# Six idle matmuls ahead of the first transpose and six behind it, in place of three and thirteen

### What is the reference?

```python
x = _layernorm(x + _L0_attn_ref(x, ...))                  # one head, rotary q and k
x = _layernorm(x + _L0_xattn_ref(x, ctx_1024, ctx_1024, mask, ...))   # 16 heads over the context
x = _layernorm(x + _L0_ffn_ref(x, ...))                   # one-head attention, then 8 experts of width 512, softmax gates
x = _layernorm(x + _L1_attn_ref(x, ...))                  # 16 heads, local band
x = _layernorm(x + _L1_xattn_ref(x, ctx_1024, ...))       # 16 heads over the context, gelu
x = _layernorm(x + _L1_ffn_ref(x, ...))                   # 8 experts of width 256, top-2 gates

# the part at the start, on which the change acts
q = hidden_states @ Wq.T + bq
k = hidden_states @ Wk.T + bk
v = hidden_states @ Wv.T + bv
q = q * t + rotate_every_two(q) * t
k = k * t + rotate_every_two(k) * t
out = softmax(einsum('bsh,bth->bst', q, k) / sqrt(64)) @ v
```

### Which lines change?

The opening idle matmuls go from three to six, and the idle matmuls between real steps are counted anew; 97 in the string become 95. The real steps are the same and in the same order.

```diff
-WARM = 3
+WARM = 6
 TENSOR = (
-    "0fffffffffffff00cd1f0fff0cd1f0c01001ffff1fff0dfff00f0w00w10f1fff1ff0ww0010w0wwwww01100g111010010000001001100100010010001"
-    "h00000001100111110110110111111011010001011011111f01110ffffff0f1fff10100f01ff11f1100ff10fffff1ffffffffffffffff1fff1fff01f"
-    "00g111f1100fffffffffff101000fffff000101h1011110111111110101")
+    "0ffffff00cd1ff0fff0cd1fff0c01001fff1ffff0dff00f0w0ff0wf10f1fff1ff0ww0010w0wwwww01100g111010010000001001100100010010001h0"
+    "0000001100111110110110111111011010001011011111f01110ffffff0f1fff10100f01ff11f1100ff10ffffff1ffffffffffffffff1fff1fff01f0"
+    "0g111f1100fffffffffff101000ffff000101h1011110111111110101")
```

### What did one profiled run look like?

One profiled execution on the slowest core, in us unless ns is written; L12 is line 12 of the kernel. 1 busy time (PEld: TensorE's weight loads), 2 busy tenths in 40 slices (PEclk: granted clock), 3 DMA queues, 4 the chain that ended last, 5 costly groups with the idle time before them and its releaser, 6 DMA issues.

```text
span 119.3 us, 3495 instructions; the slowest of 8 cores (118.8 to 119.4 us)
## 1 busy us (share of the span) xinstructions
PE 109.9 (92%) x1314; PEld 89.7 (75%) x1314; DVE 83.0 (70%) x286; ACT 60.3 (51%) x164; POOL 52.9 (44%) x89
## 2 busy tenths in 40 slices
PE   4799999999999999999999999899998999999940
PEld 0586756765799988998799986587675987899930
DVE  0229989934937664655692748985769788899991
ACT  4002332541058657977866854666579773423400
POOL 8200499999507879786924790310300103000012
PEclk9999999999999999999999999999999999999999
DMA  3999999999920000000000000000000000000001
GB/s 98 211 224 317 316 345 348 310 335 352 357 102 0 8 3 0 5 0 5 0 0 5 0 0 8 0 0 5 0 3 0 5 0 0 5 0 3 5 0 44
DMA packets 2481, 10.21 MB, mean 86 GB/s; under 512 B 408, under 2 KB 1056, under 8 KB 1568
## 3 DMA queue, kind: packets, MB, share of 16 engines
q1 hardware_dynamic: 2464, 9.98, 26.5%
HBM read 9.84 MB, written 0.13 MB: 84 GB/s over the span
## 4 chain that ended last, share of the span: by engine, by line
PE 64%; DVE 22%; issue 4%; ACT 4%; DMA 3%; POOLq 1%; POOL 0%; DVEq 0%
PE bank L404 8%; PE bank L648 7%; PE bank L407 5%; PE bank L415 5%; PE bank L409 5%; PE bank L408 5%; PE bank L547 5%; DVE probs L970 3%; DVE mx L968 3%; PE bank L697 3%; PE bank L419 3%; DVE ys L1026 3%; PE bank L530 3%; DMA head<-in_head 3%; PE bank L447 2%
## 5 line engine op out<-in xcount | busy, mean ns | idle before, releaser
L1196 POOL TENSOR_TENSOR wmix<-wmix 128x512 f16<-128x512 f32 (+1 forms) x24 | 23.8, 996 | 5.0 <-ACT wmix L862 4.1
L407 PE MATMUL bank<-x,wmix 128*128 128x128 f16 x128 | 23.7, 219 | 0.0
L409 PE MATMUL bank<-x,wmix 128*128 128x128 f16 x128 | 23.7, 219 | 0.0
L408 PE MATMUL bank<-x,wmix 128*128 128x128 f16 x128 | 23.7, 219 | 0.0
L1214 POOL TENSOR_TENSOR rstd<-ve,half 128x1 f32<-128x1 f32 x8 | 4.6, 575 | 35.8 <-DVE ve L884 35.8
L415 PE MATMUL bank<-idle 128*128 128x256 f16 x97 | 16.5, 294 | 0.0
L1210 POOL TENSOR_TENSOR h<-h 128x256 f16<-128x256 f32 x16 | 10.7, 672 | 12.9 <-ACT h L811 12.8
L407 PEld LDWEIGHTS bank<-x,wmix 128*128 128x128 f16 x128 | 12.7, 99 | 0.6 <-DVE x L1014 0.2
L408 PEld LDWEIGHTS bank<-x,wmix 128*128 128x128 f16 x128 | 12.5, 98 | 0.3
L409 PEld LDWEIGHTS bank<-x,wmix 128*128 128x128 f16 x128 | 12.5, 98 | 0.0
L415 PEld LDWEIGHTS bank<-idle 128*128 128x128 f16 x97 | 10.1, 107 | 2.8 <-issue 1.3
(11 more groups left out here) (194 smaller groups left out, 249.4 us busy)
## 6 DMA issues: line engine op xcount, KB each, us to landing
wmix<-in_wmix SPq DMA_DIRECT2D x7, 1024.0 KB, 15.9
watt<-in_watt SPq DMA_DIRECT2D x1, 900.0 KB, 18.9
watt<-in_watt SPq DMA_DIRECT2D x1, 584.0 KB, 7.1
watt<-in_watt SPq DMA_DIRECT2D x2, 256.0 KB, 3.5
head<-in_head SPq DMA_DIRECT2D x1, 192.0 KB, 3.0
cs<-in_ctx SPq DMA_DIRECT2D x1, 128.0 KB, 4.3
out<-head SPq DMA_DIRECT2D x2, 64.0 KB, 1.5
head<-in_head SPq DMA_DIRECT2D x1, 93.5 KB, 4.2
```

What stands on the lines that cost most here:

```text
L407: mm(out, left(0), right(0), start=first, stop=False, skip_group_check=check)
L408: mm(out, left(0), right(1), start=False, stop=False, skip_group_check=check)
L409: return mm(out, left(1), right(0), start=False, stop=last, skip_group_check=check)
L1196: g.tensor_tensor(wmix[:, 1, at], wmix32[:, at], wmix[:, 0, at], ALU.subtract).then_inc(*lo_by_pool.done(n))
```

### What were the times without the change?

| | before |
|---|---|
| time, median of 3 (lowest to highest) | 121.44 us (121.24 to 121.55) |
| profiled execution: its time | 121.19 us |
| its span, slowest core (all cores) | 119.4 us (118.8 to 119.4) |
| TensorE (PE) busy, of the page's core | 109.9 us, 92% |
| VectorE (DVE) busy | 83.0 us, 70% |
| ScalarE (ACT) busy | 60.3 us, 51% |
| GpSimd (POOL) busy | 52.9 us, 44% |
| idle matmuls of 256 columns (line 415) | 97, 16.5 us busy |
| loads | 9.84 MB read, DMA engines busy in the first 12 of 40 slices |

### What was predicted before the run?

TensorE was taken to set the pace where the change acts, with idle matmuls, not data, holding the first projections. 1.4 + 0.5 - 0.2 = 1.7 us less gave 119.7 us, between 118.9 and 121.0.

### Did it help?

Run time went down by 0.56%.

| | before | after |
|---|---|---|
| time, median of 20 | 121.39 us (120.81 to 121.65) | 121.09 us (119.60 to 124.92) |
| ratio to before, 95% interval | | 0.9944 (0.9921 to 0.9966) |
| profiled execution: time | 121.19 us | 121.15 us |
| span, slowest core | 119.4 us | 119.3 us |
| span, all cores | 118.8 to 119.4 us | 117.5 to 119.3 us |

The change makes the kernel faster by 0.56%, about 0.7 us; 1.7 us were forecast, and the median lies just above the range.

A forecast was written before the change was run, and what follows sets the result against it.

The forecast's parts named there:

- the 0.2 us: At the kernel's end: taken off the gain for loads and for the slowest of eight cores, 0.2 us.
- The two gains of the sum: Up to the first projections and value products on TensorE: 1.4 us net from fewer idle matmuls, 0.5 us from an earlier clock.
- The first term: Behind the first transpose: seven idle matmuls fewer, 1.5 us less, with the transpose 0.1 late; net 1.4 us earlier.
- The second: First projections and values: the gap in front closes, the clock rises near 6 us, about 0.5 us more.
- the second load of 256 KB: Later load, landing near 8.4 us, first used at 10.75: allows a gain of at most 2.3 us in all.
- The recounted idle matmuls: Idle matmuls elsewhere in the string, counted anew: said to lie mostly in waits; no size given.
- The rival named for a slower kernel: Behind the transpose TensorE stops for loads, clock stays 1.2 GHz: costs 2.4 us against 1.4 won, 122.4 us; slower 0.07.

### Why was the prediction right in direction and too large?

The kernel became faster by 0.56%, about 0.7 us, where 1.7 us were forecast (121.39 to 121.09 us in the medians; ratio 0.9944, 0.9921 to 0.9966). TensorE reached the end of its first value products 2.13 us sooner, a little more than the forecast had there; the loads that VectorE waits for, and the slowest core, took more than the 0.2 us that was set aside for them.

**The main cause of the gain is the closed gap ahead of the first transpose, and with it the earlier clock.** Six opening idle matmuls in the old kernel, with nothing else changed, gave a ratio of 0.992 (0.9892 to 0.9947), about 1.0 us. TensorE then has work from 1.18 us on, and its clock rose at 3.9 to 7.2 us on the eight cores; with three opening matmuls it stands idle for 1.0 to 1.35 us in front of the transpose, and the clock rose at 7.9 to 9.8 us. The new string with the three opening matmuls of before gave 0.9968 (0.9934 to 1.0002), 0.5 us on the typical core.

**The two gains of the sum came out.** The first term was 1.4 us for seven idle matmuls fewer, less a transpose 0.1 us late, and it was measured at the projections: they start 1.52 us sooner in the median of the cores, and 1.38 us sooner with the string changed alone. The second was 0.5 us for projections and values at a clock that rises earlier. At the end of the value products the string alone is 1.28 us ahead of before and the whole change 2.13, so the earlier clock adds 0.85 us there. Together that is 2.13 us against the 1.9 of the sum. The two gains are worth less together than each by itself, since the opening alone gives 1.55 us at this point, but the sum, which priced one behind the other, did not err by that.

**The failed step is the 0.2 us taken off for loads and for the slowest of eight cores.** The prediction named only the second load of 256 KB as a bound, at 2.3 us. The bound that acted is nearer: VectorE needs the 93.5 KB load of constants before it can finish q and k. The scores of tile 0 start 1.05 to 1.06 us behind VectorE's first use of them on seven of eight cores, at 7.47 us in the median, 0.8 us behind the end of the value products. Before the change they started at 8.59, at least 2.1 us behind that first use, and the landing did not show. So of 2.13 us at the value products 1.12 are left at the scores: the load took 1.0 us there, and the typical core's gain at the end is no larger, 1.05 us. This wait and the slowest core's 0.65 us, below, are why 0.7 us came out and not 1.7. With thirteen idle matmuls kept and six ahead the scores start at 7.46 as well, so behind the earlier clock the shorter run of idle matmuls buys nothing at this step.

What a sooner landing would give back at the end was not shown. Loading the constants first made the first weights late, and the kernel took 1.01 of before. Holding the large loads back moved VectorE's first use of the constants only from 6.27 to 5.90 us and left the ratio at 0.994. One core of the changed kernel speaks against the whole 1.0 us. Its constants landed early, and its scores start a full microsecond ahead of the median:

```profile
5.38 0.22 DVE L1174 SCALAR_TENSOR_TENSOR head<-head 128x2 f32<-128x2 f32 x1 [0.85 <-DMA head<-in_head]
6.44 0.34 PE L456 MATMUL bank<-kT,qT 128*64 128x64 f32 x4 [0.38 <-DVE kT L911]
```

Yet it spans 117.5 us, as does the core whose scores start at 7.25. Against a third core, whose scores start at 7.38 and whose span is 117.6, its lead was still 0.6 us at 21.2 us and was gone at 22.3, behind a wait of TensorE for VectorE.

**The slowest of eight cores was priced at part of the same 0.2 us; it took 0.65.** In the typical core's span the gain is 1.05 us (118.9 to 117.85), in the slowest's 0.4 (119.4 to 119.0), both with the changed kernel and the old one side by side. In the first profile after the change seven cores span 117.5 to 118.4 us and one 119.3. On that one the first load, with x of tile 0, landed late, TensorE stood idle 0.30 us at 3.9, the first weights came at 5.4, and the clock stayed at 1.2 GHz until 9.9. Two cores of one execution set a late load against a late clock: one with weights at 5.7 us and a clock at 1.2 GHz until about 9.6 spans 119.5, one with weights at 5.9 and a clock that had risen before the gap spans 118.3. The late clock, 1.2 us on this pair, outweighs the late load. The Trainium skill, "TensorE: Matmul & The Clock Gate", Part 1, states that "the default state is throttled, and activity releases the throttle". The traces agree, with a rise at 3.9 to 7.2 us where TensorE had worked without a gap since 1.18 us, and at 7.9 to 9.8 us behind the gap of the kernel before. The same part of the Trainium skill states that the number of matmuls at the slow pace changes from run to run. That agrees as well: eight cores with the same program raised their clocks up to 2.0 us apart before the change.

A gap on either side of the transpose came with the late clock: 0.30 us in front of it on the core just named, 0.62 and 0.88 us behind the idle matmuls, with none in front, on the slowest core of two other profiles (119.1 and 119.5 us, clock up at 10.3 and 9.6). It did not always: with 0.33 us behind the idle matmuls on two other cores, and 0.21 in front on one, the clock was up by 6.9 us. Eight opening matmuls with two behind, meant to close the gap in front for a late first load, gave 0.9915 (0.99 to 0.9929), but six and six with the other gaps left alone gave the same median on that chip. So how much of the slowest core's loss each of the two gaps makes stays open.

**The recounted idle matmuls were said to lie mostly in waits.** Two of them do not. From the keys of the context to the transpose for the second attention a core took 3.39 us with one idle matmul ahead of the transpose and 3.61 with three.

**The rival named for a slower kernel**, a clock left at 1.2 GHz while TensorE stops for loads, was real on single cores, as on the core of 119.5 us above. It set the time of some executions, not the sign of the change. With the constants loaded first that kernel was slower than before (ratio 1.01, 1.0067 to 1.0133). In its one profiled execution, a longer one than those in the ratio, TensorE stopped on all eight cores, and on four of them the clock rose at 10 us or later or fell back.

### What carries over to other kernels?

When idle work goes, follow the gain to the next step that needs another engine, and look in every core for the loads that this engine waits for: here a wait of up to 1.75 us on VectorE that cost nothing before took 1.0 us of a gain of 2.1 at the scores. Filler ahead of the first data also covers the jitter of the first loads on eight cores. Two changes that act on the same stretch are to be priced one behind the other: alone they gave 1.28 and 1.55 us, together 2.13. A gain on the typical core counts only as far as the slowest core has it.

### What did the runs show of the hardware?

- A small load issued sooner went with a later landing of its neighbours: with the 93.5 KB load issued beside the first load, the two loads of 256 KB took 4.5 to 6.0 us from issue to landing on the eight cores (median of the two), where the changed kernel beside it had 4.4 to 5.1. One profile of each shows it.
- The same load differs between cores of one execution by more than the effect that is measured: the first weights were there for VectorE at 3.95 to 5.40 us on the eight cores after the change.
- A wait of 0.88 us ahead of the rise of the clock was followed by a rise only at about 9.6 us. A wait of 1.17 us just behind the rise did not bring the clock down on one core; with the constants first, a wait of 0.99 us behind the rise was followed by a fall to 1.2 GHz at 7.2 us on another.
